# A layer of causal attention and mixture of experts: key blocks loaded six ahead, small steps spread over a block

**Trace summary.** How to read it: one execution, slowest core, us unless ns; L and a number is a source line. 1 busy time by engine, 2 the same in 40 slices (tenths; PEclk the granted TensorE clock), 3 DMA queues, 4 the chain that set the end, 5 groups by cost and what they waited for, 6 DMA issues and landing times. The chain is left out here.

```text
span 3693.9 us, 158317 instructions
## 1 busy us (share of the span) xinstructions
PE 3013.7 (82%) x70369; PEld 2450.1 (66%) x70369; DVE 2312.0 (63%) x3796; ACT 1461.7 (40%) x1765; POOL 1752.2 (47%) x1769
## 2 busy tenths in 40 slices
PE   6773599999978999988798989978899888489980
PEld 4442477777767777767677777767777677368760
DVE  8863366767346677763567777446677761465774
ACT  3540133444622343454133435522333455345551
POOL 5663654434457543344765434457543412212656
PEclk8886799999989999999899999989999999699995
DMA  3652111101131110013211101131110000544654
GB/s 112 184 160 62 45 35 35 31 18 30 45 97 45 40 38 27 21 37 81 63 40 37 34 20 31 37 102 44 38 33 21 29 10 16 174 132 144 206 169 134
DMA packets 259118, 245.23 MB, mean 66 GB/s; under 512 B 107929, under 2 KB 219389, under 8 KB 258317
## 3 DMA queue, kind: packets, MB, share of 16 engines
q1 hardware_dynamic: 237996, 193.67, 18.0%
q0 software_dynamic: 20448, 41.45, 3.7%
HBM read 150.44 MB, written 84.46 MB: 64 GB/s over the span
## 5 line engine op out<-in xcount | busy, mean ns | idle before, releaser
L1018 DVE TENSOR_TENSOR att_acc<-att_pair,att_acc 128x1024 f16<-128x1024 f32 x960 | 1166.0, 1223 | 421.8 <-PE att_pair L1163 211.5
L1105 ACT ACTIVATE att_pt<-att_pair 128x1024 f32<-128x1024 f32 x560 | 573.7, 1024 | 1426.1 <-PE att_pair L1145 1407.4
L1143 PE MATMUL att_pair<-att_qx,table_x 68*128 68x64 f16 x8960 | 733.0, 195 | 1.9 <-issue 1.9
L1145 PE MATMUL att_pair<-att_qz,table_z 128*128 128x64 f16 x8960 | 730.4, 195 | 3.0 <-issue 3.0
L177 POOL TENSOR_TENSOR att_qx<-att_qe,mask_i 64x1024 f16<-64x1024 f16 x128 | 239.5, 1888 | 865.8 <-PE att_po L1264 774.8
L1108 ACT ACTIVATE att_pt<-att_pair 128x1024 f32<-128x1024 f32 x528 | 514.4, 1026 | 339.1 <-PE att_pair L1183 321.4
L1145 PEld LDWEIGHTS att_pair<-att_qz,table_z 128*128 128x128 f16 x8960 | 624.8, 99 | 3.5 <-issue 3.4
L1143 PEld LDWEIGHTS att_pair<-att_qx,table_x 68*128 68x128 f16 x8960 | 622.3, 99 | 3.1 <-issue 3.0
L1264 PE MATMUL att_po<-att_pt,att_vn 128*17 128x128 f32 x17408 | 608.8, 281 | 10.1 <-ACT att_pt L1108 6.6
L1139 PE MATMUL att_pair<-att_qs,att_kn 113*128 113x64 f16 x8960 | 461.3, 195 | 133.8 <-issue 120.3
L1264 PEld LDWEIGHTS att_po<-att_pt,att_vn 128*17 128x17 f32 x17408 | 441.9, 99 | 93.2 <-issue 56.3
(11 more groups left out here) (217 smaller groups left out, 4534.0 us busy)
## 6 DMA issues: line engine op xcount, KB each, us to landing
att_qe<-s_q SPq DMA_DIRECT2D x256, 128.0 KB
moe_xs<-s_h SPq DMA_DIRECT2D x78, 256.0 KB
s_y<-moe_y SPq DMA_DIRECT2D x78, 256.0 KB, 2.5
s_v<-att_vn SPq DMA_DIRECT2D x32, 272.0 KB, 4.6
att_vn<-s_v SPq DMA_DIRECT2D x64, 136.0 KB, 2.4
s_q<-att_kq SPq DMA_DIRECT2D x64, 128.0 KB, 2.2
s_k<-att_kq SPq DMA_DIRECT2D x64, 128.0 KB, 2.4
att_qs<-s_q SPq DMA_DIRECT2D x128, 64.0 KB, 1.9
```

The source lines that it names most:

```text
L1018: dve.tensor_tensor(held, got, held, ALU.max).then_inc(max_done, 1)
L1105: act.activation(pt[:, k % 2, :, t * 64:t * 64 + 64].rearrange("p h (x c) -> p x h c", x=2), full[:, :, :].rearrange("p x (h c) -> p x h c ...
L1143: pe.matmul(groups[:, :, g], keep["table_x"][:, y:y + P], qx[0:G * D + G, s, x * (XQ // G) + g], start=False, stop=False, skip_group_check ...
L1145: last = pe.matmul(groups[:, :, g], keep["table_z"][:, y:y + P], qz[:, s, x * (XQ // G) + g], start=False, stop=(g == XQ // G - 1), skip_g ...
```

**Old kernel.**

| what | value |
|---|---|
| median of 3 runs | 3705.95 us (3699.27 to 3705.96) |
| profiled execution | 3695.91 us, span 3693.9 us |
| TensorE busy | 3013.7 us, 82% of the span |
| VectorE busy | 2312.0 us, 63% |
| POOL busy | 1752.2 us, 47% |
| ScalarE busy | 1461.7 us, 40% |

**Task.**

```
sa, ca, ga, sb, cb, gb = (silu(c) @ wmod) in six parts;  |ga|, |gb| at least 0.25
h = layernorm(x) * (1 + ca) + sa
q, k, v = heads(h @ Wq + bq), heads(h @ Wk + bk), heads(h @ Wv + bv)
bias[i, j] = q[i] . rel_key[clip(j - i + 511, 0, 511)]
attn = softmax(where(j <= i, (q . k + bias) / 4, -inf))
x = x + ga * ((attn @ v) @ Wo + bo)
h = layernorm(x) * (1 + cb) + sb
p = softmax(h @ gate_w.T + gate_b); the two best of 8 experts
x = x + gb * sum over the two: p_e * (relu(relu(h @ w1 + b1) @ w2 + b2) @ w3 + b3)
```

**Change tried.**

- A key block for the maxima comes in four DMAs of 32 partitions; a head of two quads then lies in neighbouring partitions (channel, half) and not in two runs of 16.
- For that, qq is made from a new tile qf, loaded by four more DMAs per block in the same layout, in one operation of 128 partitions with a new mask `mask_q`. POOL's expansion has six operations. `mask_q` is made in the modulation phase from a pattern that POOL fills (`odd`, five fills) and SyncE writes to memory and reads back.
- Of the first batch, key blocks 4 and 5 (keys and values: 4) are loaded at the start, without the wait for m_in[1]; after that one key block per block, six ahead (keys and values five ahead). In later batches kq 2 to 5 are loaded in block 14, the others one per block.
- In the plan, the five steps of a turn are due evenly over up to 0.8 of a block and not over the first 0.45, and norm, back, out at 0.16, 0.32, 0.48 between them; turn_h, logit and count move too. The maxima's shares stay.
- To make room: the projection's split weights lie in kq, aT in `on`, `rsum` in `sums`, a smaller `nought`.

```diff
-WITHIN, ACROSS = range(5), range(5, 7)
+WITHIN, ACROSS = range(5), range(5, 6)
-QUADS, KQ_IN = 4, 8 * 16
+QUADS, KQ_IN, QE_IN = 4, 4 * 16, 8 * 16
...
+def quad_rows(sp, dst, src, done):
+    for row in range(0, P, 2 * D):
+        sp.dma_start(dst(row // 64)[row:row + 2 * D],
+                     src[row // (2 * D) % 2, 0:D].rearrange("d (v c) t -> (d v) (c t)", v=2)).then_inc(done, 16)
+
 def load_quads(sp, io, att, m):
-    for row in range(0, P, D):
-        u, v = row // (2 * D) % 2, row // D % 2
-        sp.dma_start(att.kq[row:row + D, m % RINGK].rearrange("d c t -> d (c t)"),
-                     io["s_k"][m, u, 0:D, QUADS * v:QUADS * (v + 1)].rearrange("d c t -> d (c t)")).then_inc(att.kq_in[m % RINGK], 16)
+    quad_rows(sp, lambda half: att.kq[:, m % RINGK].rearrange("r c t -> r (c t)"), io["s_k"][m], att.kq_in[m % RINGK])
...
 def load_groups(sp, io, att, n):
+    quad_rows(sp, lambda half: att.qf[:, n % 2, (1 - half) * HQ:(1 - half) * HQ + QUADS * P], io["s_q"][n], att.qe_in[n % 2])
...
-    half = part // 6
-    return pool.tensor_tensor(att.qq[64 * half:64 * half + 64, n % 2],
-                              att.qe[0:64, n % 2, :, half * HQ:(half + 1) * HQ].rearrange("p (a c) q -> p c a q", c=QUADS),
-                              mask.unsqueeze(3).broadcast_to([64, QUADS, H // QUADS, HQ]), ALU.mult)
+    return pool.tensor_tensor(att.qq[:, n % 2],
+                              att.qf[:, n % 2, HQ:].rearrange("p (c t) -> p c t", t=P)[:, :, 0:HQ].unsqueeze(2).broadcast_to([P, QUADS, H // QUADS, HQ]),
+                              keep["mask_q"][:, :].unsqueeze(1).unsqueeze(3).broadcast_to([P, QUADS, H // QUADS, HQ]), ALU.mult)
...
+                sp.wait_ge(pool_step, 1)
+                sp.dma_start(io["s_odd"].rearrange("(o p) a -> o (p a)", o=1), odd.rearrange("o e u d v a -> o (e u d v a)")).then_inc(odd_out, 16)
+                sp.wait_ge(odd_out, 16)
+                sp.dma_start(keep["mask_q"][:, :], io["s_odd"]).then_inc(odd_in, 16)
+                sp.wait_ge(odd_in, 16)
                 sp.wait_ge(rel_ready, 1)
...
-                pool.memset(keep["iota8"][:, :], 0.0).then_inc(pool_step, 1)
+                pool.memset(keep["iota8"][:, :], 0.0)
+                pool.memset(odd[:, :, :, :, :, :], 0.0).then_inc(odd_set, 1)
+                pool.wait_ge(odd_set, 1)
+                for a4 in range(QUADS):
+                    last = pool.memset(odd[:, :, a4 // 2, :, a4 % 2, a4], 1.0)
+                last.then_inc(pool_step, 1)
...
-    NPAIR, JT = 3, 4
+    NPAIR, JT, LEAD = 3, 4, 6
...
-                    for share, step, kind in ((0.15, 0.03, "norm"), (0.35, 0.1, "back"), (0.5, 0.17, "out"))]
+                    for share, step, kind in ((0.16, 0.03, "norm"), (0.32, 0.1, "back"), (0.48, 0.17, "out"))]
-            out += [(0.75, ("turn_h", n - 2))]
+            out += [(0.88, ("turn_h", n - 2))]
-            out += [(0.3, ("logit", (n - 3) // JT))]
+            out += [(0.64, ("logit", (n - 3) // JT))]
-            out += [(0.6, ("count", (n - 4) // JT))]
+            out += [(0.64, ("count", (n - 4) // JT))]
...
-        line += [((at + 0.7) / 5.5 * 0.45, 1, at, s) for at, s in enumerate(turning)]
+        over = max(0.3, min(0.8, 1 - 8 / total))
+        line += [((at + 0.5) / 5 * over, 1, at, s) for at, s in enumerate(turning)]
-        line += [(0.5 + 0.05 * at if n > 0 else 2 + at, 2, at, s) for at, s in enumerate(late)]
+        line += [(0.45 + 0.09 * at if n > 0 else 2 + at, 2, at, s) for at, s in enumerate(late)]
...
-                        sp.wait_ge(m_in[1], 32)
-                        for j in range(4, NB):
+                        for j in range(4, LEAD):
                             load_kq(j)
+                        for j in range(4, LEAD - 1):
                             load_kv(0, j)
...
+                    if n < NBLK and i + LEAD < NB:
+                        load_kq(n + LEAD)
+                    if n + LEAD - 1 < NB:
+                        load_kv(0, n + LEAD - 1)
...
-                        for j in range(AHEAD, NB):
+                        for j in range(AHEAD, LEAD):
                             load_kq((b + 1) * NB + j)
```

More of the change, by code:

```diff
@@ L105, in __init__ @@
         self.qy = a.sb("qy", [P, 2, HQ // G, H, G], F16)
+        self.qf = a.sb("qf", [P, 2, HQ + QUADS * P], F16)
         self.qq = a.sb("qq", [P, 2, QUADS, H // QUADS, HQ], F16)
@@ L180, in expand_groups @@
                                   ALU.mult)
-    mask = keep["mask_i"][0:64, :].unsqueeze(1)
-    if part == 5:
+    if part in ACROSS:
         return pool.tensor_tensor(att.qy[64:128, n % 2], att.qe[0:64, n % 2, :, HQ:P].rearrange("p h (g i) -> p g h i", i=G),
-                                  mask.unsqueeze(1).broadcast_to([64, HQ // G, H, G]), ALU.mult)
-    half = part // 6
-    return pool.tensor_tensor(att.qq[64 * half:64 * half + 64, n % 2],
-                              att.qe[0:64, n % 2, :, half * HQ:(half + 1) * HQ].rearrange("p (a c) q -> p c a q", c=QUADS),
-                              mask.unsqueeze(3).broadcast_to([64, QUADS, H // QUADS, HQ]), ALU.mult)
+                                  keep["mask_i"][0:64, :].unsqueeze(1).unsqueeze(1).broadcast_to([64, HQ // G, H, G]), ALU.mult)
+    return pool.tensor_tensor(att.qq[:, n % 2],
+                              att.qf[:, n % 2, HQ:].rearrange("p (c t) -> p c t", t=P)[:, :, 0:HQ].unsqueeze(2).broadcast_to([P, QUADS, H // QUADS, HQ]),
+                              keep["mask_q"][:, :].unsqueeze(1).unsqueeze(3).broadcast_to([P, QUADS, H // QUADS, HQ]), ALU.mult)
 def phase_modulation(nc, io, keep, prj, att):
@@ L207, in phase_modulation @@
         after = a.sb("after", [G, TABW], F16)
+        odd = a.sb("odd", [1, 2, 2, D, 2, QUADS], F16)
         tick = a.sb("tick", [P, B])
@@ L215, in phase_modulation @@
         rel_ready, table_out, table_in = a.sem("rel_ready"), a.sem("table_out"), a.sem("table_in")
+        odd_set, odd_out, odd_in = a.sem("odd_set"), a.sem("odd_out"), a.sem("odd_in")
         with nc.Block() as block:
@@ L447, in _ @@
                         if parts[0] == 0:
-                            pool.wait_ge(att.qe_in[n], 64)
+                            pool.wait_ge(att.qe_in[n], QE_IN)
                         for part in parts:
@@ L764, in phase_attention @@
         kq, qy, qq = first.kq, first.qy, first.qq
-        nought = a.sb("nought", [P, CH], F16)
+        nought = a.sb("nought", [P, P], F16)
         pt = a.sb("pt", [P, 2, H, P])
@@ L785, in phase_attention @@
         topi = a.sb("topi", [P, JT, 8], U32)
-        sums, rsum = a.sb("sums", [P, JT]), a.sb("rsum", [P, JT])
+        sums = a.sb("sums", [P, JT])
         pairs = [a.ps(f"pair{n}", [P, 2, CH]) for n in range(NPAIR)]
@@ L885, in expand @@
                 def expand(n):
-                    pool.wait_ge(qe_in[n % 2], n // 2 * 64 + 64)
+                    pool.wait_ge(qe_in[n % 2], (n // 2 + 1) * QE_IN)
                     pool.wait_ge(max_done, last_max[n - 2] + 1)
@@ L1084, in bank @@
                         link(dve.reduce_sum(sums[:, :], ex[:, :, :], AX.X))
-                        link(dve.reciprocal(rsum[:, :], sums[:, :]))
-                        link(dve.tensor_tensor(keep["probs"][:, blocks, :], ex[:, :, 0:2], rsum[:, :].unsqueeze(2).broadcast_to([P, JT, 2]), ALU.mult))
+                        link(dve.reciprocal(sums[:, :], sums[:, :]))
+                        link(dve.tensor_tensor(keep["probs"][:, blocks, :], ex[:, :, 0:2], sums[:, :].unsqueeze(2).broadcast_to([P, JT, 2]), ALU.mult))
                 def weigh(n, j, k):
@@ L1120, in _ @@
                 pe.wait_ge(made, 2)
-                pe.matmul(po[:, :, :].rearrange("p c t -> p (c t)"), nought[:, 0:P], nought[:, :], start=True, stop=True)
+                pe.matmul(po[:, :, :].rearrange("p c t -> p (c t)"), nought[:, :], qz[:, 0, 0:CH // (H * G)], start=True, stop=True)
                 def pair_free(unit):
@@ L1666 @@
 SCRATCH = {
+    "s_odd": ([P, QUADS], F16),
     "s_rel": ([2, D, RELW], F16),
```

6 lines of the change are left out of this document (3 added, 3 removed).

**Outcome.** New time over old: 0.955, so faster.

The changed kernel takes 3536.7 us, median of 8 runs (3529.86 to 3547.91); the kernel before, on the same chip, 3704.4 (3697.07 to 3713.61). The ratio is 0.955, 95% interval 0.9534 to 0.9566: 168 us less, where 158 were forecast. The profiled execution took 3544.4 us, its span 3542.4. A line of attention before stands about 21 lines further down now (L1173 is L1194, L1018 is L1039).

The account below looks back on a forecast made before the run. TensorE sets the pace, held at the start by SyncE's issuing, then POOL, and later by small steps on bank pk. 63 + 18 + 90 - 13 + 0 = 158 us off 3705.95 gives 3548 us; range 3490 to 3645.

Parts of the forecast that it names:

- no train at the start: First batch's start: without SyncE's train of loads, most of TensorE's stall in block 1 goes; 63 us saved, bounds 45 to 74.
- six operations on POOL: Heads of three later batches: one expansion operation fewer lets the row of maxima leave earlier; 18 us saved, bounds 6 to 30.
- small steps even: Blocks 6 to 14: small steps spread apart, so they no longer crowd on bank pk; 90 us saved, bounds 40 to 126.
- late row: Third and fourth block of a batch: the row goes behind out and normalisation, 3 us late once a batch; -13 us.
- before attention: Modulation and projection: new fills and issues against fewer VectorE operations; put at 0 us, bounds -5 and +8.
- Block-14 bursts: Loads at block 14: 112 issues become 16, but keys come four blocks before use; put at nothing.
- work at full clock + the 2.5 us idle of block 9: Measure for blocks 6 to 14; for block 10, 45.7 + 2.5 = 48.2 against 56.6, 8.4 us saved.
- rival (a): Even spread brings nothing, as TensorE only waits elsewhere, on VectorE's maxima; 68 us saved in all, 3638 us; chance 0.23.
- The case that the forecast allowed 5 us for: Modulation: VectorE's table conversion is through before POOL's large fills begin; up to 20 us less wait, 5 allowed.

Follow-up runs that it names:

- only the start: Kernel before with one edit: the first batch's key blocks loaded six ahead, one a block, in 13 DMAs each as before; 3635.08 us, ratio 0.9811.
- old places: Changed kernel with all shares of the plan as before, loads and expansion as changed; 3609.92 us, ratio 0.9748.
- eight DMAs: Changed kernel with a key block in eight DMAs of 16 partitions, no qf, and seven expansion operations on POOL; 3569.9 us, ratio 0.9645.
- half folds: Changed kernel, but VectorE folds only half the columns of each unit of maxima, leaving out half of the scores; 3456.15 us, ratio 0.9335.
- later folds: Changed kernel with the whole maxima of blocks 9 to 13 dealt a little later, power 0.8; 3484.94 us, ratio 0.9406.
- large fills first: Changed kernel with the new mask's small fills behind POOL's two large ones and SyncE's mask round trip behind its other loads; 3539.22 us, ratio 0.9559.

**Why the forecast held, and which term did not.**

| step | forecast | measured |
|---|---|---|
| no train at the start | 63 | 70 (only the start) |
| six operations on POOL | 18 | 23, with the next row but one (only the start to old places); 35 (undone, with the loads) |
| small steps even, with the late row | 90 - 13 = 77 | 73 (undone) |
| before attention | 0 | 3, not told from 0; some 6 in the traces |
| sum | 158 | 167 by ratios along the path |

Kernel before, only the start, old places, changed kernel: on this path each step adds one part, 70, 23 and 73 us, and the parts have to add up to the whole. The 23 hold the new loads, the six operations and what lies before attention. Undone from the other end the operation comes to 35; the two are known to 11 and 9 us, so that they differ is not shown. The forecast's bounds, added term by term, come to about 55 to 235 us, which is 3470 to 3650 and not 3490 to 3600.

*Start.* The mechanism is shown: issues set the train's length, and POOL's late expansion hands it to TensorE. 63 lies at the edge of what was measured, 63 to 77.

*POOL.* The operation is on the path at the batch's head, as argued. Its size there was off, 18 forecast: blocks 0 to 2 of the three later batches show 23 us in the one comparison (eight DMAs against the changed kernel) and 22 in the other (only the start against old places). The first batch has such a head too once its stall is gone. Whether the operation is wholly hidden in mid-batch is not settled.

*Block-14 bursts.* Nothing, as forecast: only the start keeps the burst, 84 to 88 issues in block 14 of a batch, and old places has 30 with the small steps at the same shares; over the four batches blocks 14 and 15 differ by 0.5 us.

*Small steps.* This is the term that was put together wrongly; that its sum came out is luck. Forecast for blocks 6, 7, 8 and 14 was (4.4 + 3 + 1 + 3) x 4 = 46 us; these with 5, 9 and 15 gave 72. For block 10 and 11 it was (8.4 + 2.5) x 4 = 44; they gave 23 - 13 = 10, and 12 and 13 took 8 of that back. The step that failed is "work at full clock + the 2.5 us idle of block 9" for block 10. It had two faults. The work: 45.7 us came from halving the way between blocks 9 and 11, but block 10 has the gate's products, which neither of those has. This row stands in the changed kernel's block 10 (busy us, mean ns):

```profile
L1254 PE MATMUL att_pk<-att_gw,att_hT 128*128 128x8 f32 x16 | 2.0, 257 | 0.0
```

With the clock at 1.00, block 10 holds 47.3 us of work, not 45.7. The idle time: there it became waits on VectorE's folds, as rival (a) had it, though only in blocks 10 to 13 (waits at pk there fell from 19 us to 0, and those on folds rose by 20). That these kept the blocks long is shown by half folds and later folds: with either, block 10 comes to 49.7 or 50.8 us. The argument against (a), that block 9 runs at 95% with the same VectorE load, did not reach blocks with more far key blocks. A load of 76% did not say whether a fold is done when its buffer is wanted.

*Late row.* The row does stand behind the normalisation, as forecast, and the waits for it come to 9 us. Sending it earlier takes them away, but puts 6 us of waits on pk in their place, and the time stays the same within error.

*Before attention.* The case that the forecast allowed 5 us for happened: the conversion got through, for some 6 us in the traces.

**What to carry to other kernels.**

When one wait is spread away, ask which buffer is next at the same place: here the bank pk cleared in blocks 6 to 14, the pair buffers took over in blocks 10 to 13, and dealing the folds a little later (power 0.8) gave a further 53 us. Interpolate the work of a block only between blocks that hold the same kinds of work. And a queue that issues one load after another is a resource with a length of its own: in a train of small loads like this one, count issues as well as bytes.

**What had not been expected of the hardware.**

VectorE's conversion of 16 x 769 elements takes 0.55 us in the changed kernel and 21.18 us with POOL's large fills first; it then ends at 27.38, 0.4 us after both fills. The Trainium skill, SBUF — State Buffer, section "Who interferes with whom", says that a VectorE cast may use the port pair that it shares with GpSimd, that this is an exclusive lock, and that the engine which issues first keeps it for its whole instruction while the other is fully blocked. The trace agrees, once POOL's instruction before the fills is read too. This row is from the run with the large fills first:

```profile
6.06 0.34 POOL L296 TENSOR_SCALAR_AFFINE_SELECT att_which<-att_which 4x64 f16<-4x64 f16 x1
```

The conversion is recorded from 6.20 and the first fill only from 6.37, but POOL had been at work on this select since 6.06, and the fills follow it without a gap. So the conversion waited for three instructions of POOL and not for one. In the changed kernel it begins at 6.42, between two selects:

```profile
6.18 0.25 POOL L294 TENSOR_SCALAR_AFFINE_SELECT mask_i<-mask_i 64x4 f16<-64x4 f16 x1
6.50 0.53 POOL L292 TENSOR_SCALAR_AFFINE_SELECT mask_i<-mask_i 64x4 f16<-64x4 f16 x1
```

Here the conversion goes first, until 6.97, and POOL's next select takes 0.53 us instead of 0.25. That the shared ports are the cause is the page's account; the rows show only who waited.

Of the clock: in block 10 it is 1.00 in both versions with fewer waits on the fold, 0.97 in the changed kernel's third batch, 0.91 in its first, and 0.86 with the old places, where its TensorE work reads 54.26 us instead of 47.3. In the changed kernel's third batch a wait of 1.46 us on a fold ends at 2000.14, and the granted clock is 0.50 from 2000.26 to 2003.67. So such a wait cost more than its length: what followed it ran partly at 1.2 instead of 2.4 GHz.
